# Decoder layer: the softmax weights of five of eight head pairs turned in 32x32 blocks and moved by DMAs

## The edit

The softmax weights of pairs 1 to 5 aren't turned by TensorE. VectorE turns them as 32x32 blocks inside `probs`' rows (two instructions a head), in an order in which one block row of the result is contiguous; 16 DMAs for each pair, 32 partitions each, move the block rows to the partitions that they belong to. ScalarE rounds the moved tile to the high part in two instructions (7 and 6 tiles of both heads, 1792 and 1536 elements a partition), and GpSimd subtracts for the low part. A third pair of rooms for high and low parts, and those for the blocks, lie over weights and inputs that are no longer needed. The sums of a moved pair run from two heads after it on, in six portions; pair 6 is closed ahead of pair 5. Pairs 0, 6 and 7 are turned by TensorE as before. `RING` is empty, so the scores keep their four banks.

```diff
+        moved_in = (at("moved0", lo_at, F32), at("moved1", lo_at + 4 * 2 * SKT, F32), room_x)
+        third_hi, third_lo = at("third_hi", w_at, F32R), at("third_lo", x_at, F32R)
...
+        TURNED_BY_PE = (0, 6, 7)
+        MOVED = [j for j in range(NP) if j not in TURNED_BY_PE]
+        SUMMED = [0, 1, 2, 3, 4, 6, 5, 7]
+        CLOSED_AT = {4: 0, 8: 1, 10: 2, 12: 3, 14: 4}
+        SPLIT = 7
...
+        def blocks(j):
+
+            room = (room_p, room_c)[j % 2]
+            return room[:, 0:2 * SKT].rearrange("p (a i n) -> p a i n", a=2, i=NQ)
+
+        def moved(rooms, j):
+
+            return rooms[j % 3][:, :].rearrange("p (a i n) -> p a i n", a=2, i=NQ)
+
+        def moved_part(rooms, j, k):
+            return moved(rooms, j)[:, :, :, (0, SPLIT * QD)[k]:(SPLIT * QD, RANGE)[k]]
...
+        RING = range(12, 12)
+
+        def score_slot(u, c):
+
+            return (4, 5, 0, 1, 2, 3)[(CH * (u - RING.start) + c) % 6] if u in RING else c
+
+        def score_bank(u, c):
+            slot = score_slot(u, c)
+            return ps_s[:, slot, :] if slot < 4 else ps_t[slot - 4][:, :]
...
+            for n, j in enumerate(MOVED):
+                sp.wait_ge(blocks_done, 4 * (n + 1))
+                if j >= 3:
+                    sp.wait_ge(av_mm, place(j - 3) + 1)
+                src, dst = blocks(j), moved(moved_in, j)
+                for shift in range(NQ):
+                    for i in range(NQ):
+                        to = (i + shift) % NQ
+                        sp.dma_start(dst[to * QD:(to + 1) * QD, :, i, :],
+                                     src[i * QD:(i + 1) * QD, :, to, :]).then_inc(moved_got[j % 2], 16)
...
+                for k in range(2):
+                    pool.wait_ge(movedhi_done, 2 * n + k + 1)
+                    pool.tensor_tensor(moved_part(rooms_lo, j, k), moved_part(moved_in, j, k), moved_part(rooms_hi, j, k).bitcast(F32),
+                                       ALU.subtract).then_inc(movedlo_done, 1)
+                    pool.wait_ge(movedlo_done, 2 * n + k + 1)
...
-                    pe.wait_ge(exp_done, CH * (u - 1) + c + 1)
+                    if exps_before(u, c):
+                        pe.wait_ge(exp_done, exps_before(u, c))
+                    else:
+                        pe.wait_ge(ptlo_done, TG + score_slot(u, c) - 1)
...
+                    if j in MOVED and s in (0, HALF):
+                        pe.wait_ge(movedhi_done, n + 1 + (s > 0))
+                    if j in MOVED and s in (2 * SPLIT, HALF + 2 * (KT - SPLIT)):
+                        pe.wait_ge(movedlo_done, n + 1 + (s > HALF))
...
-            AV_STEPS = 3 * KT
-            AV_CUTS = (0, 3, 6, 18, 18, 21, 25, AV_STEPS, AV_STEPS)
+            MORE = HALF + 2 * (KT - SPLIT)
+            WEIGHED = {
+                (2, 0): (0, 0, 3), (2, 1): (0, 3, 6), (2, 2): (0, 6, 18),
+                (3, 0): (0, 18, 21), (3, 1): (0, 21, 25), (3, 2): (0, 25, AV_STEPS),
+                (14, 1): (6, 0, 6), (14, 2): (6, 6, 18), (14, 3): (6, 18, 28),
+            }
+            for j in MOVED[:-1]:
+                u = 2 * j + 4
+                WEIGHED |= {(u, 2): (j, 0, SPLIT), (u, 3): (j, SPLIT, 2 * SPLIT), (u + 1, 1): (j, 2 * SPLIT, HALF),
+                            (u + 1, 2): (j, HALF, HALF + 6), (u + 1, 3): (j, HALF + 6, MORE),
+                            (u + 2, 0): (j, MORE, AV_STEPS)}
...
                 if u + 1 < H:
                     scores(u + 1, 0)
                     if u == 0:
                         pe.wait_ge(t_done, 1)
-                    turn(u, 0)
+                    if by_pe:
+                        turn(u, 0)
                     scores(u + 1, 1)
                     if u == 0:
                         pe.wait_ge(qc_dve, 1)
                     some(0)
-                    turn(u, 1)
+                    if by_pe:
+                        turn(u, 1)
                     scores(u + 1, 2)
                     scores(u + 1, 3)
                     some(1)
...
+                    if u in CLOSED_AT:
+                        project(CLOSED_AT[u])
...
+                    weigh(6, 28, AV_STEPS)
                     turn(u, 0)
-                    some(1)
+                    weigh(5, 0, SPLIT)
                     turn(u, 1)
-                    some(2)
-                    some(3)
-                    last = NP - 1
+                    weigh(5, SPLIT, HALF)
+                    turn(u, 2)
+                    project(6)
+                    weigh(5, HALF, MORE)
+                    turn(u, 3)
+                    weigh(5, MORE, AV_STEPS)
                     z_last = ps_s[:, 0, 0:2 * P]
...
+            def round_moved(j, k):
+
+                act.wait_ge(moved_got[j % 2], 16 * NQ * NQ * sum(i % 2 == j % 2 for i in MOVED if i <= j))
+                act.activation(moved_part(rooms_hi, j, k), moved_part(moved_in, j, k),
+                               ACT.Copy).then_inc(movedhi_done, 1)
+
             def copy_z(j):
-                act.wait_ge(av_mm, j + 1)
-                if j >= 2:
-                    act.wait_ge(y_mm, j - 1)
-                act.activation(z_sb[:, j % 2, :, :], ps_z[:, 0:2 * P].rearrange("p (a n) -> p a n", a=2),
+                n = place(j)
...
             for u in range(H):
+                by_pe = u // 2 in TURNED_BY_PE
                 exps(u, 1)
-                if u > 0:
+                if u > 0 and (u - 1) // 2 in TURNED_BY_PE:
                     round_turned(u - 1, 3)
-                if u % 2 == 0 and u >= 4:
-                    copy_z(u // 2 - 2)
+                if u in CLOSED_AT:
+                    copy_z(CLOSED_AT[u])
+                if u // 2 - 2 in MOVED:
+                    round_moved(u // 2 - 2, u % 2)
                 exps(u, 2)
-                round_turned(u, 0)
+                if u == H - 1:
+                    copy_z(6)
+                if by_pe:
+                    round_turned(u, 0)
                 exps(u, 3)
-                round_turned(u, 1)
+                if by_pe:
+                    round_turned(u, 1)
                 if u == 0:
                     round_queries(4)
-                round_turned(u, 2)
+                if by_pe:
+                    round_turned(u, 2)
                 if u + 1 < H:
                     exps(u + 1, 0)
...
+            def turn_blocks(u, k):
+
+                j, row = u // 2, probs[:, u % 2, :]
+                if k == 0:
+                    if j >= 3:
+                        dve.wait_ge(moved_got[j % 2], 16 * NQ * NQ * sum(i % 2 == j % 2 for i in MOVED if i < j))
+                    elif u % 2 == 0:
+                        dve.wait_ge(keys_split, 2)
+                    dve.wait_ge(exp_done, CH * u + 2)
+                    tiles = slice(0, EARLY)
+                else:
+                    dve.wait_ge(exp_done, CH * u + CH)
+                    tiles = slice(EARLY, KT)
+                src = row.rearrange("p (t i n) -> p t i n", i=NQ, n=QD)[:, tiles]
+                dst = blocks(j)[:, u % 2].rearrange("p i (t n) -> p t i n", n=QD)[:, tiles]
+                dve.transpose(dst, src).then_inc(blocks_done, 1)
...
+                more, by_pe = u + 1 < H, u // 2 in TURNED_BY_PE
+                before = u - 1 if u > 0 and (u - 1) // 2 not in TURNED_BY_PE else None
+                if before is not None:
+                    turn_blocks(before, 0)
+                if before is not None and before % 2 == 1:
+                    turn_blocks(before, 1)
                 if more:
                     maximum(u + 1, 0)
-                if u > 0:
+                if before is not None and before % 2 == 0:
+                    turn_blocks(before, 1)
+                if u > 0 and before is None:
                     rest_turned(u - 1, 3)
+                j = u // 2 - 2
                 if j >= 0 and u % 2 == 0:
-                    inverted = mark(inverse_weights(j))
+                    inverted[j] = mark(inverse_weights(j))
                 if more:
                     maximum(u + 1, 1)
-                rest_turned(u, 0)
+                if by_pe:
+                    rest_turned(u, 0)
                 if more:
                     exp_bias(u + 1)
-                rest_turned(u, 1)
-                rest_turned(u, 2)
+                if by_pe:
+                    rest_turned(u, 1)
+                    rest_turned(u, 2)
```

More of the change, by code:

```diff
@@ L33, in decoder_layer @@
     NP = H // 2
+    QD = 32
+    NQ = P // QD
     KT = -(-SK // P)
@@ L36, in decoder_layer @@
     FT = KT - 1
+    SKT = KT * P
+    EARLY = 8
+    RANGE = KT * QD
     SKP = SK + SK % 2
@@ L56, in sem, with at, part, part3 @@
             return ctx.enter_context(nc.semaphore(name))
[L59 to L64, removed]
+        def at(name, offset, dt):
+            return nc.alloc_sbuf_tensor_at(name, [P, 2 * SKT], dt, offset=offset)
+        room_p, room_c = sb("room_p", [P, 4 * HV]), sb("room_c", [P, 2 * SKT])
+        w_at = nc.sbuf_base
+        room_w = sb("room_w", [P, 4 * HV])
+        x_at = nc.sbuf_base
```

(142 more changed lines are left out.)

61 lines of the change are left out of this document (34 added, 27 removed).

## The computation

```python
q = (query @ Wq + bq).reshape(b, sq, N_HEAD, KEY_DIM)
k = (key @ Wk + bk).reshape(b, key.shape[1], N_HEAD, KEY_DIM)
v = (value @ Wv + bv).reshape(b, value.shape[1], N_HEAD, VALUE_DIM)
scores = jnp.einsum('bqhd,bkhd->bhqk', q, k) / TEMP
attn = jax.nn.softmax(scores, axis=-1)
out = jnp.einsum('bhqk,bkhd->bqhd', attn, v).reshape(b, sq, N_HEAD * VALUE_DIM)
out = out @ Wo + bo + residual
```

## Where the time went without the edit

| | |
|---|---|
| time, median of 3 runs | 167.18 us (166.76 to 168.06) |
| span of the profiled execution | 165.7 us, the slowest of 8 cores |
| TensorE busy | 152.2 us (92%) |
| VectorE busy | 111.2 us (67%) |
| ScalarE busy | 96.5 us (58%) |
| GpSimd busy | 28.2 us (17%) |
| first exponential of head 0 to the end of head 15's last | 50.4 to 146.4 us |
| three passes of a 512-column score chunk, one after the other | 95.31 to 96.26 us |
| one step of the sums, start to start | about 0.117 us |
| GpSimd, a subtraction of 128 x 1536 | 3.44 us |
| loads at the start | up to 298 GB/s |

### Profiler output for the unedited kernel

One profiled execution on the slowest core, in us unless ns is written; L12 is line 12 of the kernel. 1 busy time (PEld: TensorE's weight loads), 2 busy tenths in 40 slices (PEclk: granted clock), 3 DMA queues, 4 the chain that ended last, 5 costly groups with the idle time before them and its releaser, 6 DMA issues.

```text
span 165.7 us, 3648 instructions; the slowest of 8 cores (162.2 to 165.7 us)
## 1 busy us (share of the span) xinstructions
PE 152.2 (92%) x1059; PEld 133.9 (81%) x1059; DVE 111.2 (67%) x284; ACT 96.5 (58%) x272; POOL 28.2 (17%) x39
## 2 busy tenths in 40 slices
PE   3559999998698899999999999999999999999874
PEld 3359777767597687999999999999999999999443
DVE  0345863343987886888977977977977877845532
ACT  0534875323618678677677668668659659664001
POOL 2241678002998200000000000000000000000110
PEclk9965996559999999999999999999999999999999
DMA  4889988100000000000000000000000000000000
GB/s 76 235 285 298 276 213 241 51 0 0 4 0 0 0 0 4 2 0 6 0 0 0 6 0 0 4 0 2 4 0 2 0 4 0 0 4 0 2 0 16
DMA packets 6848, 7.18 MB, mean 43 GB/s; under 512 B 749, under 2 KB 5934, under 8 KB 6830
## 3 DMA queue, kind: packets, MB, share of 16 engines
q1 hardware_dynamic: 6830, 6.96, 15.1%
HBM read 6.89 MB, written 0.07 MB: 42 GB/s over the span
## 4 chain that ended last, share of the span: by engine, by line
PE 80%; DVE 6%; DMA 4%; issue 4%; ACT 2%; POOL 1%; SPq 1%; DVEq 0%; ACTq 0%; POOLq 0%
PE ps_zy L590 19%; PE ps_t L580 14%; PE ps_s L567 7%; PE ps_s L571 7%; PE ps_s L568 7%; DMA w_pq<-in_pq 4%; PE ps_s L590 3%; PE ps_t L413 2%; PE ps_t L478 2%; PE ps_zy L616 2%; PE ps_t L468 2%; PE ps_zy L448 1%; PE ps_s L506 1%; PE ps_s L448 1%; ACT probs L831 1%
## 5 line engine op out<-in xcount | busy, mean ns | idle before, releaser
L842 ACT ACTIVATE pt_hi<-ps_t 128x512 fp32r<-128x512 f32 x64 | 33.1, 517 | 26.3 <-PE ps_t L580 25.3
L1050 DVE TENSOR_REDUCE mx<-ps_s 128x1 f32<-128x288 f32 (+1 forms) x64 | 35.4, 571 | 14.4 <-PE ps_s L571 14.3
L1078 DVE TENSOR_TENSOR pt_lo<-ps_t,pt_hi 128x512 fp32r<-128x512 f32 x64 | 36.3, 583 | 3.7 <-ACT pt_hi L842 3.5
L831 ACT ACTIVATE probs<-ps_s,ebias 128x512 f32<-128x512 f32 (+1 forms) x64 | 37.7, 593 | 0.7 <-DVE ebias L1069 0.6
L580 PE MATMUL ps_t<-ident,probs 128*128 128x128 f32 (+1 forms) x208 | 33.4, 273 | 0.4 <-ACT probs L831 0.4
L580 PEld LDWEIGHTS ps_t<-ident,probs 128*128 128x128 f32 (+1 forms) x208 | 24.8, 140 | 3.7 <-issue 1.1
L567 PE MATMUL ps_s<-ctx_hi,qf_hi 128*128 128x288 f32 (+1 forms) x64 | 25.9, 404 | 0.9 <-ACT probs L831 0.9
L590 PE MATMUL ps_zy<-pt_hi,keys_hi 128*128 128x256 f32 (+1 forms) x91 | 26.3, 289 | 0.0
L590 PE MATMUL ps_zy<-pt_lo,keys_hi 128*128 128x256 f32 (+1 forms) x91 | 26.0, 286 | 0.0
L590 PE MATMUL ps_zy<-pt_hi,keys_lo 128*128 128x256 f32 (+1 forms) x91 | 25.4, 280 | 0.0
L571 PE MATMUL ps_s<-ctx_hi,qf_lo 128*128 128x288 f32 (+1 forms) x64 | 22.2, 347 | 1.5 <-DVE qf_lo L1035 1.5
(11 more groups left out here) (192 smaller groups left out, 243.0 us busy)
## 6 DMA issues: line engine op xcount, KB each, us to landing
ctx_raw<-in_ctx_t SPq DMA_DIRECT2D x1, 800.5 KB, 9.4
keys_raw<-in_ctx_k SPq DMA_DIRECT2D x1, 768.0 KB
w_pk<-in_pk SPq DMA_DIRECT2D x1, 512.0 KB, 5.8
w_pq<-in_pq SPq DMA_DIRECT2D x1, 512.0 KB, 7.2
w_pv<-in_pv SPq DMA_DIRECT2D x1, 512.0 KB, 9.0
w_wo<-in_wo SPq DMA_DIRECT2D x1, 512.0 KB, 10.9
w_wv<-in_wv_t SPq DMA_DIRECT2D x1, 512.0 KB, 11.3
w_po<-in_po SPq DMA_DIRECT2D x1, 512.0 KB, 11.1
```

The costliest lines, as they stand in the source:

```text
L831: act.activation(probs[:, u % 2, CUTS[c]:CUTS[c + 1]], ps_s[:, c, 0:w], ACT.Exp, bias=ebias[:, u:u + 1], scale=TEMP, accum_out=sums[:, u, ...
L842: act.activation(hi, src, ACT.Copy).then_inc(pthi_done, 1)
L1050: return dve.tensor_reduce(mx[:, u, c:c + 1], ps_s[:, c, 0:chunk_width(c)], AX.X, ALU.max)
L1078: dve.tensor_tensor(lo, src, hi.bitcast(F32), ALU.subtract).then_inc(ptlo_done, 1)
```

## A guess before measuring

TensorE bounds the kernel before, at 6.30 us a head; after the change a loop through the four score banks does. Heads 2 to 5 give -3, heads 6 to 15 +18, the tail +2: +17, so 184 us, range 174 to 193.

## Measured

The kernel now needs 18.7% more time.

The kernel takes 198.79 us (197.96 to 198.84) where it took 167.21 us: ratio 1.187, 95% interval 1.183 to 1.191. The direction was forecast, the size was not: 184 us with a range to 193 us was said.

What follows compares the result with a forecast made beforehand.

Steps and rivals of the forecast that it cites:

- a second loop takes over: Heads 2 to 5: last exponential, freed bank, next scores, maximum, bias, exponentials; at least 5.25 us, about 5.3 a head, 3 us gained.
- 2 us were estimated: VectorE, each head: block transposes, estimated 2 us, replace subtractions of about 2.3 us.
- The rounding costs 1.68 and 1.46 us inside the loop: From head 6 on, ScalarE rounds 1792 or 1536 moved elements between two exponentials: 6.9 and 6.7 us a head.
- The copy of the sum waits about 1.7 us: Heads 8, 10, 12, 14: copy of Z waits about 1.7 us for closing sums, copies for 0.4; 9 us a head.
- From the last scores to the next exponential it stays 2.06 us: Each head's loop: from last scores through maximum and bias to the next exponential takes 2.06 us.
- The moves have about 10 us and take 7 to 9: Moves of 1.7 MB a pair: estimated 7 to 9 us at the loads' rate, with about 10 us available.
- Heads 6 to 15 come to 77 us: Heads 6 to 15, to the last exponential: about 77 us where they took 59, plus 18.
- The tail grows by 2 us: Tail: gains 18 steps of pair 5, plus 2 us.
- A lower granted clock could add more: With TensorE busy for two thirds of each head, a lower granted clock could add time; no size given.
- two thirds were forecast: TensorE after the change: busy for two thirds of each head.
- the forecast gain: Heads 2 to 5: about 5.3 us each, 3 us gained.

## Looking back

### Why the prediction had the side right and the size wrong

The main cause of the measured 31.6 us: ScalarE's rounding of the moved weights and its copy of the summed context were put between a head's exponentials, inside the loop last exponential, bank, next scores, maximum, bias, next exponentials; and GpSimd's subtraction, started by that rounding, held the operation that makes the bias (the hold, below). With the rounding and the copy behind the last exponential and the bias made from one SBUF tensor (both edits, below) the kernel took 177.42 us instead of 198.79; 21.4 of the 31.6 us are these two together (7.5 and 4.3 us alone). The gain of the change, 130 transposes less on TensorE, went to waits: TensorE stood 25.6 us for exponentials between 63 and 175 us.

Step by step:

- *TensorE bounds the kernel before, 6.3 us a head; then a second loop takes over: 3.19 us of exponentials and 2.06 us from the last scores to the next exponential, 5.25 us a head and 3 us gained in heads 2 to 5.* Right in kind, and near in number partly by luck. The 3.19 us count the four accumulator reads in full, but they overlap the exponentials: in head 5 of the kernel after all of it stands between 80.51 and 82.92 us, 2.41 us. What filled the difference had no term: the last scores began 0.24 to 0.81 us after the last exponential had ended, and the next exponential came up to 2.98 us after them (heads 2 to 4). Heads 2 to 5 came to 5.5 to 6.6 us, 23.5 us in sum, a gain of 1.4 us. VectorE's two block transposes a head, 1.23 and 0.83 us (2 us were estimated), stand ahead of and between the maxima, and ScalarE waited 3.1 us for the bias ahead of heads 4 and 5; that the transposes lengthen the loop is read from the timeline and was not tested alone.
- *The rounding costs 1.68 and 1.46 us inside the loop, some 16 us in ten heads.* The lengths were right, 1.69 and 1.48 us; the price was too large by more than half. Moved out of the loop, with the copy already out and the bias from one tensor, the rounding gave back 6.6 us (184.01 to 177.42): 7.0 in heads 6 to 11, where the forecast had 9.4, and nothing in heads 12 to 15, where ScalarE also rounds TensorE's own transposes. Part of the 7.0 us may be shorter waits for moved weights, 4.4 us in sum with the rounding inside and 1.4 behind. Once the rounding stood behind the last exponential, heads 6 to 11 came to 6.07 us on average, not to the 5.25 us that the sum took for a head without it, and ScalarE still waited 21.8 us for the bias between 63 and 175 us.
- *The copy of the sum waits about 1.7 us in heads 8, 10, 12 and 14; with the copy 9 us in all.* Right in mechanism and near in size: the waits were 1.91, 1.95, 2.40 and 2.74 us, and putting the copy alone behind the last exponential gave 10.5 us (184.01 against 194.46 us, both with the bias from one tensor). It wasn't spread as the sum has it: only 2.6 us of it came in heads 6 to 11, where ScalarE waited 2.09 us for moved weights in head 10 instead, and 8.2 in heads 12 to 15.
- *From the last scores to the next exponential it stays 2.06 us.* This is the step that failed. From head 6 to head 14 it took 2.5 to 3.7 us, 28.5 us in nine heads where 18.5 were reckoned; in the kernel before it was 1.94 to 2.07 us in the same heads. The forecast had no term for GpSimd in it. But the one-element operation for the bias, with two tensor inputs in SBUF, took 1.70 us instead of 0.22 in head 6 and ended with GpSimd's 4.02 us subtraction, at 96.56 and 96.55 us; in each of heads 6 to 14 it ended within 0.03 us of a subtraction's end. Summed over these heads it is 8.7 us longer than 0.22 us a head. With one tensor input and per-partition scalars it took 0.27 us in every head, the nine steps came to 22.4 us, and the kernel took 194.46 us, 4.3 us less. So this step alone does not make the whole miss: 194.46 us is still 10.5 us above the forecast.

  With the rounding already late, the same edit was worth 191.25 - 177.42 = 13.8 us: the hold depends on when the subtraction starts, not on how much it does.

  The Trainium skill, page SBUF — State Buffer, section "SBUF: two separate sides", says that a VectorE operation with two SBUF inputs and a GpSimd operation that reads SBUF take one shared pair of ports for the whole instruction, and that whichever starts first fully blocks the other. The trace agrees on the wait, and in all these heads it was VectorE that waited, also where its record begins 0.03 us ahead of GpSimd's (107.14 and 107.17 us, with rounding and copy late).
- *The moves have about 10 us and take 7 to 9.* Too short: SyncE took 586 ns for each of the 16 DMAs of a pair and about 10 us for all of them, and each landed 2.2 us after its issue (median). ScalarE waited 2.09 us for the first pair, once. With both edits heads 6 to 11 were as quick as before the change (36.4 us) with all the moves in them, so the moves are no main cause; once other waits go, they show (5.8 us of waiting in the kernel with six banks).
- *Heads 6 to 15 come to 77 us.* 85.3 us were measured, 87.15 to 172.44. The hold (8.7) and the one wait for the moves (2.1) are larger in sum than this difference of 8 us: not all of the hold is on the path, and the rounding was priced too high.
- *The tail grows by 2 us.* It grew by 5.8 us, 19.1 to 24.9. TensorE had 18 more steps of sums to do for the pair that closes late, some 2 us, waited 1.89 us for the accumulation of an earlier projection before the next one, and had the last transposes behind those sums:

```profile
174.62 0.60 PE L685 MATMUL ps_t<-ident,probs 128*128 128x128 f32 x4
177.11 0.68 PE L738 MATMUL ps_zy<-w_vo,z_sb 128*128 128x128 f32 x4 [1.89 <-DVE y L1261]
```

- *A lower granted clock could add more.* It did, and no term of the sum holds it. The clock was 0.79 between 86 and 122 us, where it was 1.00 before, and came back to 0.95 in that window when the waits went, so it follows from the waits at least in part. TensorE was busy for 69% of that window (24.96 of 36 us), two thirds were forecast. Head 5 gives a price. It has the same instructions in the kernel after and in the one with rounding and copy late; these windows of the two hold its twelve score passes (length, then busy us and instructions of PE, PEld, DVE, ACT, POOL, then granted clock, DMA share, GB/s):

```profile
81.40:85.80 4.40, 4.34 (x12) 3.47 (x12) 2.65 (x5) 1.52 (x6) 0.00 (x0) 0.50 0.53 126
```

```profile
80.60:83.10 2.50, 2.45 (x12) 1.90 (x12) 1.62 (x4) 1.51 (x6) 0.00 (x0) 1.00 0.70 168
```

At 0.50, the lower level, the head took 6.64 us, at 1.00 it took 5.51. These 1.1 us are most of the 1.6 us that heads 2 to 5 fell short of the forecast gain. The scores that run in heads 6 and 7 of the kernel after were at the lower level too, 0.43 us from one 512-column pass to the next against 0.23; what that cost was not measured alone.

By stages the 14.8 us between 184 and 198.79 us are 1.6 us in heads 2 to 5, about 9 in heads 6 to 15 and 3.8 in the tail.

The four banks are part of the loop: with six for heads 3 to 11, and the bias from one tensor, the kernel took 187.60 us against 194.46. That kernel still waits 5.8 us for moved weights. What stays open is the cause of the last 10.2 us, 177.42 against 167.19 us. The traces show where they lie: heads 12 to 15, in which the rounding meets TensorE's own transposes, took 27.6 us against 21.6, and the tail 26.3 against 19.1; the stages before them gained 2.6 us. No run tests why.

### What to carry to other kernels

When work leaves the bounding engine, draw the next loop through semaphores and buffers and ask of each new instruction on the other engines whether it stands inside it; an engine that is idle half of its time can still be late. Put copies and roundings where their engine waits for the loop, and test such edits together with what else holds the loop: two here gave 7.5 and 4.3 us alone and 21.4 together. A GpSimd operation of some microseconds beside a small VectorE operation that reads two SBUF tensors is a wait as long as what is left of it.

### What the runs showed of the hardware

- The hold is by where the inputs lie. In the kernel after, while GpSimd's subtraction ran from 92.53 to 96.55 us, VectorE's maxima with PSUM inputs kept their length (0.46 us for 288 columns), a reduction over three SBUF values took 0.15 us, and only the operation with two SBUF tensors was held. Two tensor inputs of which one lies in PSUM were not held, nor was the same kind of operation, `SCALAR_TENSOR_TENSOR`, with one input in PSUM: inside GpSimd's subtraction the kernel after shows 0.69 us for the first, and the kernel with both edits 0.35 us for the second, as outside of it.

```profile
143.84 3.99 POOL L460 TENSOR_TENSOR pt_lo<-moved,pt_hi 128x1792 fp32r<-128x1792 f32 x1 [6.39 <-ACT pt_hi L983]
144.84 0.69 DVE L1230 TENSOR_TENSOR pt_lo<-ps_t,pt_hi 128x512 fp32r<-128x512 f32 x1 [3.17 <-ACT pt_hi L978]
...
146.82 1.03 DVE L1219 SCALAR_TENSOR_TENSOR nb<-mx,t_bk 128x1 f32<-128x1 f32 x1
```

```profile
108.00 3.49 POOL L460 TENSOR_TENSOR third_lo<-room_x,third_hi 128x1536 fp32r<-128x1536 f32 x1 [0.20 <-POOL third_lo L460]
...
109.92 0.35 DVE L1261 SCALAR_TENSOR_TENSOR y<-ps_zy,rsum,y 128x128 f32<-128x128 f32 x1
```

- The view of one line gives the warning as a maximum. In the kernel before, that operation took 218 to 220 ns, but 1183 ns once, in head 0, from 48.85 to 50.03 us, while GpSimd subtracted low parts of the keys from 46.57 to 50.01 us. The hold was in the trace before the change:

```profile
L1067 DVE SCALAR_TENSOR_TENSOR nb<-mx,t_bk x16: 218/220/1183, 48.8 to 142.6; 128x1 f32<-128x1 f32 x16
```

- Small DMAs are bounded by their issue here. The view of the line that issues them, lengths as min/median/max ns:

```profile
L357 SPq DMA_DIRECT2D room_x<-room_p x16: 585/586/595, 89.7 to 99.1; - x16
```

16 DMAs of 104 KB, 1.7 MB, took about 10 us, some 170 GB/s, where the loads at the start reach 301 GB/s.
- A VectorE block transpose of 128 x 1024 float32 values took 1.23 us and one of 128 x 640 0.83 us, though it reads and writes SBUF. Neither grew beside GpSimd's work: in the kernel with both edits one of 128 x 1024 took 1.25 us from 92.07 us on, inside a subtraction from 91.34 to 95.41 us.
